# FFN softmax weights normalised by POOL in the first query block and by VectorE in the second

## What was changed

POOL keeps the multiplication of the first query block (t = 0). That of the second (t = 1) is done by DVE, right behind the reciprocals of the same head, and raises a new semaphore `f_normed_late`. PE's transposes wait for both. DVE waits for its own reciprocal before it multiplies.

```diff
--- before.py
+++ after.py
@@ -246,7 +246,7 @@
     routed, r_exped, top_exped, b_picked = count("route_step", 11), count("r_exped"), count("top_exped"), count("b_picked", KF)
     w_loaded = [count(f"{n}_loaded", 16 * KF) for n in ("wq", "wk", "wv")]
     w_hi, w_split, b_gated = count("w_hi", 3), count("w_split", 3), count("b_gated", 2)
-    f_maxed, f_biased, f_recip, f_normed = (count(n, KF) for n in ("f_maxed", "f_biased", "f_recip", "f_normed"))
+    f_maxed, f_biased, f_recip, f_normed, f_normed_late = (count(n, KF) for n in ("f_maxed", "f_biased", "f_recip", "f_normed", "f_normed_late"))
     fatt_hi = count("fatt_hi", KF // 2)
 
 
@@ -879,6 +879,7 @@
             def turn(k):
                 o = bank[("fturn", k), b]
                 pe.wait_ge(*f_normed(b, k + 1))
+                pe.wait_ge(*f_normed_late(b, k + 1))
                 pe.wait_ge(*freed[("fturn", k), b])
                 for kk in range(TT):
                     for t in range(TT):
@@ -1469,6 +1470,8 @@
             def recips(k):
                 dve.wait_ge(*empty[("fs", k), b])
                 v.reciprocal(f_rec[:, k, :], f_sum[:, k, :]).then_inc(f_recip.sem)
+                dve.wait_ge(*f_recip(b, k + 1))
+                v.tensor_scalar(p_f[k % 2][:, 1, :], p_f[k % 2][:, 1, :], f_rec[:, k, 1:2], g_bc[:, k:k + 1], ALU.mult, ALU.mult).then_inc(f_normed_late.sem)
                 yield
 
             def turned(k):
@@ -1652,9 +1655,7 @@
 
             def norms(k):
                 pool.wait_ge(*f_recip(b, k + 1))
-                for t in range(TT):
-                    n = g.tensor_scalar(p_f[k % 2][:, t, :], p_f[k % 2][:, t, :], f_rec[:, k, t:t + 1], g_bc[:, k:k + 1], ALU.mult, ALU.mult)
-                n.then_inc(f_normed.sem)
+                g.tensor_scalar(p_f[k % 2][:, 0, :], p_f[k % 2][:, 0, :], f_rec[:, k, 0:1], g_bc[:, k:k + 1], ALU.mult, ALU.mult).then_inc(f_normed.sem)
                 yield
 
             for _ in range(7):
```

## What the kernel has to compute

```python
x = layernorm(x + attn(x, Wqkv, Wout))
x = layernorm(x + xattn(x, ctx, ctx, ...))
x = layernorm(x + ffn(x, ...))

def ffn(x, ...):                        # per sequence
    dist = softmax(mean(x @ Wr + br, axis=tokens))
    top_vals, top_idx = top_k(dist, 4)  # 4 of 16 heads
    g = gates of the picked heads       # softmax of the sparse distribution
    Qk, Kk, Vk = g * (Q, K, V of the picked heads)      # each 256 x 64
    scores = Qk @ Kk.T / sqrt(64)       # 256 x 256 per head
    attn = softmax(scores, axis=-1)
    out = attn @ Vk                     # concatenated: 256 x 256
    return out @ Wo + bo
```

## The kernel as it stood

| | |
|---|---|
| time, median of 3 runs | 2569.34 us (2567.0 to 2573.73) |
| profiled execution, its own time | 2565.48 us |
| its span | 2563.7 us |
| busy: PE, PEld | 2275.3 us (89%), 1853.5 us (72%) |
| busy: DVE | 1913.1 us (75%) |
| busy: ACT | 1423.1 us (56%) |
| busy: POOL | 702.9 us (27%) |
| chain that ended last, by engine | PE 46%, DVE 30%, ACT 10%, issue 10%, POOL 3% |
| granted TensorE clock, mean share of full speed | 0.98 |

### One profiled run, no edit

How to read it: one execution, slowest core, us unless ns; L and a number is a source line. 1 busy time by engine, 2 the same in 40 slices (tenths; PEclk the granted TensorE clock), 3 DMA queues, 4 the chain that set the end, 5 groups by cost and what they waited for, 6 DMA issues and landing times.

```text
span 2563.7 us, 55641 instructions
## 1 busy us (share of the span) xinstructions
PE 2275.3 (89%) x20672; PEld 1853.5 (72%) x20672; DVE 1913.1 (75%) x4589; ACT 1423.1 (56%) x4586; POOL 702.9 (27%) x1066
## 2 busy tenths in 40 slices
PE   3879999999999999999999999999999999999964
PEld 3657777777777777777777777777777777777753
DVE  3568787777778777878777777877787877787853
ACT  3445665565565556565556565555656555656532
POOL 0122233222233222223322223322222332222321
PEclk9899999999999999999999999999999999999976
DMA  4010111111111111011111111111101111111111
GB/s 114 18 34 26 42 43 51 51 49 32 38 34 50 51 51 42 26 43 42 51 51 45 33 41 34 51 50 51 42 26 42 43 50 51 43 34 34 34 34 41
DMA packets 267472, 109.94 MB, mean 43 GB/s; under 512 B 215234, under 2 KB 248258, under 8 KB 267202
## 3 DMA queue, kind: packets, MB, share of 16 engines
q1 hardware_dynamic: 258498, 89.61, 14.0%
q10 hardware_dynamic: 8704, 16.78, 1.7%
HBM read 89.57 MB, written 16.78 MB: 41 GB/s over the span
## 4 chain that ended last, share of the span: by engine, by line
PE 46%; DVE 30%; ACT 10%; issue 10%; POOL 3%; SPq 1%; DMA 1%; POOLq 0%; DVEq 0%; ACTq 0%
PE ps_g L593 36%; PE ps_g L601 7%; ACT p_a L944 4%; DVE neg_max L1232 3%; PE ps_s L593 3%; DVE qk L1225 2%; DVE decay L1352 2%; DVE ctx_t L1383 2%; DVE x_tok L1288 2%; POOL qk_rot L1569 2%; DVE ctx_t L1381 2%; DVE ln_stat_b L1195 1%; DVE ln_stat_a L1195 1%; DVE f_max L1463 1%; ACT p_all L944 1%
## 5 line engine op out<-in xcount | busy, mean ns | idle before, releaser
L944 ACT ACTIVATE p_a<-ps_s,neg_max 128x128 f32<-128x128 f32 (+1 forms) x1024 | 415.2, 442 | 63.5 <-DVE neg_max L1232 63.5
L593 PE MATMUL ps_g<-x_t_hi,wqkv_hi 128*128 128x256 f32 x1024 | 302.2, 295 | 18.5 <-DVE p_t L1261 17.1
L593 PE MATMUL ps_g<-x_t_lo,wqkv_hi 128*128 128x256 f32 x1024 | 287.2, 280 | 0.0
L593 PE MATMUL ps_g<-x_t_hi,wqkv_lo 128*128 128x256 f32 x1024 | 287.2, 280 | 0.0
L1232 DVE TENSOR_REDUCE neg_max<-ps_s 128x2 f32<-128x256 f32 (+1 forms) x512 | 257.2, 543 | 5.0 <-PE ps_s L593 5.0
L1656 POOL TENSOR_SCALAR p_all<-p_all,f_rec,g_bc 128x256 f32<-128x256 f32 x256 | 152.3, 607 | 361.9 <-DVE f_rec L1471 361.9
L1569 POOL TENSOR_TENSOR qk_rot<-qk_rot,const 128x512 f32<-128x512 f32 x128 | 164.6, 1286 | 291.4 <-DVE qk_rot L1218 291.2
L944 ACT ACTIVATION_READ_ACCUMULATOR p_a<-ps_s,neg_max 128x1 f32 x1024 | 234.5, 229 | 0.0
L995 ACT COPY p_t<-ps_g 128x384 f32<-128x384 f32 x256 | 119.2, 479 | 196.4 <-PE ps_g L601 193.9
L601 PE MATMUL ps_g<-const,p_a 128*128 128x128 f32 x1536 | 223.2, 284 | 4.3 <-ACT p_t L995 1.4
L593 PEld LDWEIGHTS ps_g<-x_t_hi,wqkv_hi 128*128 128x128 f32 x1024 | 195.5, 191 | 31.5 <-DVE p_t L1261 23.2
(11 more groups left out here) (203 smaller groups left out, 6247.5 us busy)
## 6 DMA issues: line engine op xcount, KB each, us to landing
x_tok<-in_x SPq DMA_DIRECT2D x32, 512.0 KB, 3.6
ctx<-in_ctx SPq DMA_DIRECT2D x64, 256.0 KB, 3.4
p_all<-in_L_ffn_Wq SPq DMA_DIRECT2D x128, 128.0 KB, 2.6
pt_all<-in_L_ffn_Wk SPq DMA_DIRECT2D x128, 128.0 KB, 3.0
y_out<-in_L_ffn_Wv SPq DMA_DIRECT2D x128, 128.0 KB, 3.1
out<-y_out ACTq DMA_DIRECT2D x32, 512.0 KB, 2.8
x<-in_L_attn_Wqkv SPq DMA_DIRECT2D x2, 512.0 KB, 7.6
p_all<-in_L_attn_Wqkv SPq DMA_DIRECT2D x1, 512.0 KB, 4.1
```

Of the source, the lines that this page charges most:

```text
L593: return nc.tensor.matmul(o, l, r, start=first, stop=last)
L944: return nc.scalar.activation(o, i, f, **kw)
```

## A guess before measuring

The bound was a chain of waits alternating between PE, DVE and ACT, through ACT at the FFN softmax's normalisation. 0.6 minus 0.1, or 0.5 us for each of 32 sequences, is 16 us slower: 2584 us, range 2564 to 2604.

## Measured

The kernel now needs 0.83% more time.

The change makes the kernel slower: 2590.09 us (median of 4 runs, 2589.11 to 2593.51) against 2568.33 us before (median of 4 runs, one more than in the table above). The ratio is 1.0083, with a 95% interval from 1.007 to 1.0096. The profiled execution took 2590.71 us, its span is 2589.0 us.

The account below looks back on a forecast made before the run.

Parts of the forecast that it names:

- POOL's relief: FFN softmax: PE's 0.8 us wait for POOL shrinks, its 0.7 us wait for ACT grows; gain 0.1 us per sequence.
- The main cause: FFN softmax normalisation: DVE gets four new operations per sequence, 1.3 us, of which 0.6 us count on the path.
- The size of DVE's operation: DVE's new normalising operation: 0.33 us each, estimated from a comparable one with twice the columns at 540 ns.
- The first pair: First two DVE operations delay rotary work by 0.7 us or more; DVE's 0.6 us wait takes up most.
- The second pair: Second two DVE operations, 0.7 us, stand between maxima for ACT's exponentials; some 0.5 us on the path.
- Contention: DVE's new operations take longer where POOL runs simultaneously; a 16-element DVE operation took 1015 ns beside POOL's additions.
- The sum: Whole kernel: 0.6 minus 0.1, or 0.5 us for each of 32 sequences, is 16 us slower.

## Afterwards

### Why the prediction was right

The prediction was that the kernel would become slower, 2584 us, because DVE gets more work in a place where it is followed closely, and POOL's relief wins almost nothing. Measured were 2590.09 us against 2568.33 us. The direction and the cause held; several of its steps were off in size, and one in kind. (Its sum of 16 us on top of the 2569.34 us that it started from gives 2585 us, not 2584.)

**The main cause.** DVE does four more operations per sequence, 414 ns each, right behind the reciprocals, and what stands behind them in DVE's order is waited for. A run with DVE's four operations and no normalisation on POOL took 2586.97 us, against 2566.82 us for the kernel before beside it: nearly the whole loss. A run with POOL's half taken away and nothing given to DVE took 2566.37 us against the same 2566.82 us: the relief of POOL is worth nothing that can be measured. With the change in the first of the two pairs of heads alone the kernel took 2578.73 us, in the second alone 2582.25 us, so both places cost.

**POOL's relief.** The prediction counted 0.1 us per sequence as gain, and said that PE's wait of 0.8 us for POOL would shrink and its 0.7 us wait for ACT's exponentials grow by as much. The gain is nil (ratio 0.9999, from 0.999 to 1.0009), but that step was wrong: the wait didn't shrink. PE's transposes of the third head also wait until ACT has copied the attention weights out of a PSUM bank, and in the pass read ACT was done at 1357.48 us, POOL at 1357.50 us. With POOL earlier the same 0.8 us stand in the trace, with ACT as the releaser. So the second half of that step, that the wait for the exponentials would have taken up a gain, was not put to the test. That wait stayed at 0.7 us with POOL relieved, and fell to 0.2 us in the changed kernel, where new waits of PE for DVE's copies, 0.9 us together, come ahead of it.

**The size of DVE's operation.** Estimated were 0.33 us, from an operation on twice the columns that takes 540 ns; measured were 414 ns. Half the columns thus saved only 126 ns of 540. A straight line through the two points gives the estimate of (540 - 414) / 256 = 0.49 ns a column and 0.29 us that don't depend on the columns. The Trainium skill says in "VectorE: DVE Perf Modes", section "Mode 2×_2P — use both read ports for one tensor", that such an operation on SBUF handles two fp32 elements in a cycle; at the page's 0.96 GHz that makes an estimate of 0.52 ns a column, near the 0.49 ns of the two points.

**The first pair.** The prediction held that DVE's 0.6 us wait for the first transposes would take up most of the first two operations, and left 0.1 us per sequence. The wait did vanish, but the traces show 0.28 us lost there: behind the two operations comes the rotary work, which goes from DVE to POOL and back to DVE, and a wait further on doesn't give back what this chain has lost. DVE copies the first transposes almost at its old place in the pass, but then stands 0.3 us for POOL's part of the rotary work, which it didn't before. With this pair alone PE stands 0.2 or 0.5 us for DVE's rotary work, in the two passes read.

**The second pair.** Counted were 0.5 us per sequence through the maxima for ACT's exponentials; the traces show 0.35 us. The path is the one that was named: ACT now waits 0.2 us for the maxima, which it didn't there before. DVE reaches the last of these maxima 0.92 us later, counted from the reciprocals of the pair, and 0.57 us of that were slack of ACT, against the 0.2 us that the prediction gave it.

**Contention.** The prediction feared that DVE's operation would take longer beside POOL's. The new one doesn't: 414 ns beside POOL's normalisation, 413 ns without. There the one that pays is POOL: three of its four operations start less than 0.1 us after DVE's (1359.72 against 1359.64 us) and take 0.69 us, against 0.55 us in the kernel before. (The fourth runs later, beside DVE's rotary addition, and takes 1.07 us; one of the eight took 0.99 us before.) The Trainium skill says in "SBUF — State Buffer", section "SBUF: two separate sides", that POOL and a DVE operation that uses both read ports share a port pair, and that whichever starts first holds it for its whole instruction. That the first one isn't disturbed agrees with the trace. The extent doesn't: POOL's operation became 0.14 us longer, while DVE's is recorded for over 0.3 us after POOL had started. For the whole kernel this is worth nothing that can be told from noise: with no normalisation on POOL at all the ratio to before is 1.0079, from 1.0048 to 1.0109, and with POOL's half 1.0083.

Two other places show that DVE can be the one that pays. The 1015 ns of a 16-element operation, on which the fear rested, are the mean of 30 operations of 1.07 us, each of which started 0.7 us after an addition of POOL had begun and ended within 0.03 us of it, and of two of 0.22 us without one. And with the first pair changed alone, DVE's rotary addition took 0.98 us instead of 0.69 us in 14 of 30 passes, beside POOL's normalisation of the second head, and these passes were 0.29 us longer than the rest. What decides which of the two pays there was not tried.

**The sum.** 0.28 + 0.35 us make up a pass that is 0.64 us longer (76.40 against 75.76 us). Over the 30 steady passes the loss is 22 us: some 18 us of this kind, and 4 us in three passes that were longer by another 1.3 us each, by the clock that is told of below. The remaining 3 us between the two profiled executions lie at the start and the end of the program. The prediction's 0.5 us for each of 32 sequences, 16 us, came near by luck, as its errors offset each other: the first pair was taken too small (0.1 for 0.28 us), the second too large (0.5 for 0.35 us), and 0.1 us were taken off for a gain that isn't there.

### What to carry to other kernels

Halving the work of an engine that ends a wait wins only if nothing else ends that wait at the same moment: before moving work, look at what else has to be done by then, because the trace names only the last releaser, and another that came 0.02 us before it, unnamed, leaves no gain. Work that goes to an engine with 25% idle time is still not free: what counts is whether the instructions behind it in that engine's order are waited for. A chain that goes to another engine and back passes a delay on before a later wait can absorb it.

### What the runs showed of the hardware

TensorE's clock fell in passes where it never had before. In the profiled execution before, and in those with POOL relieved or the first pair of heads changed alone, the granted clock is 1.00 in every 20 us slice from 250 to 2350 us. In the three in which DVE had the new operations of the second pair it fell in three or four passes, which then took 77.4 to 77.7 us, 1.3 us more than their neighbours. One of them in the kernel after, by window (window, sum, busy time of PE, PEld, DVE, ACT and POOL, granted clock, DMA share, GB/s):

```profile
986.00:989.50 3.50, 1.84 (x14) 1.19 (x12) 3.46 (x10) 3.30 (x15) 2.07 (x4) 0.99 0.00 0
989.50:992.50 3.00, 3.00 (x30) 1.80 (x34) 1.85 (x4) 2.04 (x8) 0.00 (x0) 0.50 0.01 3
```

The clock goes to 0.50, the level of 1.2 GHz, for about 3 us, right behind a stretch in which PE was busy 1.84 of 3.5 us. In the kernel before PE was busy 2.68 us in the same stretch of a pass:

```profile
1356.70:1360.20 3.50, 2.68 (x31) 1.79 (x29) 3.50 (x9) 3.50 (x17) 2.79 (x6) 1.00 0.00 0
```

In most passes of the kernel after the same low stretch (1.84 us) is followed by the full clock, as in this one:

```profile
1369.10:1372.60 3.50, 1.84 (x14) 1.26 (x13) 3.46 (x10) 3.30 (x15) 2.01 (x4) 1.00 0.01 2
1372.60:1375.60 3.00, 2.84 (x58) 1.90 (x58) 2.28 (x7) 2.42 (x9) 0.00 (x0) 1.00 0.00 0
```

So the emptier stretch goes with the fall but doesn't always bring it; why most passes are spared stays open. The three falls of the kernel after are worth about 4 us of the 25 us between the two spans.
